# Two graph layers: gathers that skip empty slots, with a bound check and a word per slot in the mask

**Profiler page.** How to read it: one execution, slowest core, us unless ns; L and a number is a source line. 1 busy time by engine, 2 the same in 40 slices (tenths; PEclk the granted TensorE clock), 3 DMA queues, 4 the chain that set the end, 5 groups by cost and what they waited for, 6 DMA issues and landing times. The chain is left out here.

```text
span 2168.5 us, 83511 instructions
## 1 busy us (share of the span) xinstructions
PE 2000.2 (92%) x33551; PEld 1614.8 (74%) x33551; DVE 1305.1 (60%) x2535; ACT 1086.6 (50%) x1532; POOL 750.9 (35%) x753
## 2 busy tenths in 40 slices
PE   3896999999999598988969999999999999999698
PEld 1455888888888343444548999999999999999554
DVE  4654333333332358777747777777777777777544
ACT  2662222222222333222147888888888888888411
POOL 1000000000000005999955555555555555555100
PEclk9998999999999799999979999999999999999899
DMA  5005444434441462232279999999999999999384
GB/s 179 0 0 214 149 177 157 145 145 169 168 147 68 109 170 83 86 110 84 74 258 303 311 313 314 318 322 322 317 317 315 310 315 314 317 319 322 112 293 155
DMA packets 170311, 450.08 MB, mean 208 GB/s; under 512 B 58803, under 2 KB 62900, under 8 KB 166134
## 3 DMA queue, kind: packets, MB, share of 16 engines
q0 software_dynamic: 64912, 266.50, 36.1%
q1 hardware_dynamic: 100998, 119.64, 17.2%
q10 hardware_dynamic: 4320, 62.92, 7.6%
HBM read 396.49 MB, written 52.50 MB: 207 GB/s over the span
## 5 line engine op out<-in xcount | busy, mean ns | idle before, releaser
L1736 POOL DMA_INDIRECT gt_kv<-key_value_rows,all_key_at x448 | 477.4, 1066 | 442.9 <-PE gt_psO L1806 421.1
L602 PE MATMUL ga_psO<-l_emx,ga_colsT 128*128 128x260 f16 x4096 | 473.9, 273 | 0.0
L1834 ACT ACTIVATE gt_kT<-gt_psK 128x1024 f16<-128x1024 f16 x448 | 456.0, 1018 | 14.6 <-PE gt_psK L1772 14.5
L602 PEld LDWEIGHTS ga_psO<-l_emx,ga_colsT 128*128 128x128 bf16 x4096 | 386.7, 97 | 54.7
L1924 DVE TENSOR_TENSOR gt_plo<-gt_e,gt_phi 128x512 f16<-128x512 f32 x544 | 376.7, 692 | 80.4 <-DVE gt_phi L1921 9.7
L1841 ACT ACTIVATE gt_e<-gt_psS 128x512 f32<-128x512 f32 x544 | 325.5, 598 | 182.0 <-PE gt_psS L1792 181.2
L1804 PE MATMUL gt_psO<-gt_kv,gt_phi 128*128 128x65 f16 x3584 | 376.2, 193 | 3.2 <-DVE gt_plo L1924 0.9
L1792 PEld LDWEIGHTS gt_psS<-gt_q,gt_kT 128*128 128x128 f16 x8704 | 328.3, 98 | 65.9 <-issue 1.8
L1805 PE MATMUL gt_psO<-gt_kv,gt_phi 128*128 128x64 f16 x3584 | 376.6, 195 | 0.8 <-issue 0.8
L1806 PE MATMUL gt_psO<-gt_kv,gt_plo 128*128 128x65 f16 x3584 | 375.2, 192 | 0.4 <-issue 0.4
L1792 PE MATMUL gt_psS<-gt_q,gt_kT 128*128 128x64 f16 x8704 | 343.6, 193 | 0.6 <-issue 0.6
(11 more groups left out here) (194 smaller groups left out, 2024.4 us busy)
## 6 DMA issues: line engine op xcount, KB each, us to landing
ga_rows<-in_adj ACTq DMA_DIRECT2D x30, 2048.0 KB, 7.6
key_value_rows<-pj_row SPq DMA_DIRECT2D x32, 514.0 KB, 3.1
gt_q<-query_tiles SPq DMA_DIRECT2D x128, 128.0 KB
l0v_xm<-in_x SPq DMA_DIRECT2D x8, 1024.0 KB
ga_xt<-in_x SPq DMA_DIRECT2D x32, 256.0 KB
x<-ga_x SPq DMA_DIRECT2D x32, 256.0 KB
pj_h<-x SPq DMA_DIRECT2D x8, 1024.0 KB
query_tiles<-pj_query SPq DMA_DIRECT2D x64, 128.0 KB, 2.5
```

Source lines behind the costliest of these rows:

```text
L602: mm = nc.tensor.matmul(psO[:, k, b, 0:sh.GC], colsT[:, k, j * P:(j + 1) * P], emx[:, j, q, b * sh.GC:(b + 1) * sh.GC], start=j == 0 and q ...
L1736: nc.gpsimd.indirect_dma_start(out=kv[:, j, :], out_offset=None, in_=rowD, in_offset=bass.IndirectOffsetOnAxis(ap=key_at[:, T, j:j + 1], a ...
L1834: nc.scalar.activation(kT[:, j % KEYS, :], psK[:, j % 2, :], ACT.Copy).then_inc(keys_ready, 1)
```

**Starting point.**

| what | us |
|---|---|
| median of 3 runs | 2170.5 (2168.97 to 2171.15) |
| the profiled execution, its own time | 2170.1 |
| span of its trace | 2168.5 |
| TensorE matmuls busy (share of span) | 2000.2 (92%) |
| VectorE busy | 1305.1 (60%) |
| ScalarE busy | 1086.6 (50%) |
| GpSimd busy | 750.9 (35%) |
| gathers (GpSimd, 448 of them) | 477.4 busy, 1066 ns each; 442.9 idle before them |
| projection matmuls in `project` (780 of 128x512) | 179.6 busy, 1.5 idle before them |
| gather queue: 64,912 packets, 266.50 MB | 36.1% of 16 engines' span |

**Computes.**

```python
h = maximum(layernorm(x), 0)
q, k, v = (einsum('nd,hdk->hnk', h, W) for W in (Wqs, Wks, Wvs))     # 8 heads of 64
scores = einsum('hqk,hmk->hqm', q, k) / 8 + 0.01*eye - 1e16*(1 - max(adj, eye))
att = softmax(scores, -1)
x = x + einsum('hqm,hmk,hko->qo', att, v, Wo)
```

**Change tried.** Places that no key takes get a number beyond the bound (N), and the indirect DMA, now with a bound check, leaves them out; the place then keeps what an earlier tile put there. In the first tile they keep the row of zeros. So that old adjacency bits don't count, `project` writes a word per slot place (all ones where a key is, else 0), and the mask takes the bits through an AND with that word, in one more VectorE operation per slot group, with a wait between it and the next. Naming the keys of a tile takes two more VectorE operations, and a wait.

```diff
--- before.py
+++ after.py
@@ -1201,6 +1201,7 @@
         hot = s.sb("hot", [P, 4, E, P], F16)
         key_code = s.sb("key_code", [P, NT, E], F16)
         own = s.sb("own", [P, len(OWN), NT], F16)
+        beyond = s.sb("beyond", [P, 2, SL], F32)
         psT = s.ps("psT", [P, 2, 512])
         psP = s.ps("psP", [P, 4, 512])
         psI = s.ps("psI", [P, 2, 512])
@@ -1240,6 +1241,7 @@
         picks_ready = s.sem("picks_ready")
         slotted = s.sem("slotted")
         named = s.sem("named")
+        empty = s.sem("empty")
         block = s.block()
 
         LAST = NGR * OUTS - 1
@@ -1604,7 +1606,10 @@
 
                 dve.wait_ge(slotted, T + 1)
                 of = psI[:, T % 2, :]
-                nc.vector.tensor_scalar(key_at[:, T, :], of[:, 0:SL], float(N // 2), None, ALU.add).then_inc(named, 1)
+                nc.vector.tensor_scalar(c.taken[:, T, :], of[:, 0:SL], 0.0, 65535.0, ALU.not_equal, ALU.mult)
+                nc.vector.tensor_scalar(beyond[:, T % 2, :], of[:, 0:SL], 0.0, 0.0 if T == 0 else float(2 * N), ALU.is_equal, ALU.mult).then_inc(empty, 1)
+                dve.wait_ge(empty, T + 1)
+                nc.vector.scalar_tensor_tensor(key_at[:, T, :], of[:, 0:SL], float(N // 2), beyond[:, T % 2, :], ALU.add, ALU.add).then_inc(named, 1)
                 nc.vector.tensor_copy(own_at[:, T, :], of[:, SL:SL + len(OWN)]).then_inc(named, 1)
 
             low_weights(1, 0)
@@ -1670,6 +1675,7 @@
     with ExitStack() as ctx:
         s = Scope(nc, ctx, "gt")
         kv = s.sb("kv", [P, SL, sh.RW], F16)
+        bit = s.sb("bit", [P, SL, BW], U16)
         word = s.sb("word", [P, SL, P], U16)
         mask = s.sb("mask", [P, SL, P], F16)
         own = s.sb("own", [P, SF + 2, P], F16)
@@ -1734,7 +1740,8 @@
                     if T > 0:
                         pool.wait_ge(applied, 2 + SL * (T - 1) + j + 1)
                     nc.gpsimd.indirect_dma_start(out=kv[:, j, :], out_offset=None, in_=rowD,
-                                                 in_offset=bass.IndirectOffsetOnAxis(ap=key_at[:, T, j:j + 1], axis=0)).then_inc(slot_in[j], 16)
+                                                 in_offset=bass.IndirectOffsetOnAxis(ap=key_at[:, T, j:j + 1], axis=0),
+                                                 bounds_check=sh.N, oob_is_err=False).then_inc(slot_in[j], 16)
             spread_bad(nc, pool, bad, bad_ready, bad_spread)
 
         @block.sync
@@ -1890,7 +1897,11 @@
                 for j in range(a, b):
                     dve.wait_ge(slot_in[j], 16 * T + 16)
                 dve.sem_inc(waited, 1)
-                of = kv[:, a:b, ds(sh.KV + T * BW + halves[0] * HW, n // 16)].bitcast(U16)
+                of = bit[:, a:b, 0:n // 16]
+                nc.vector.tensor_tensor(of, kv[:, a:b, ds(sh.KV + T * BW + halves[0] * HW, n // 16)].bitcast(U16),
+                                        c.taken[:, ds(T, 1), a:b].rearrange("p o j -> p (o j)").unsqueeze(2).broadcast_to([P, b - a, n // 16]), ALU.bitwise_and).then_inc(expanded, 1)
+                dve.wait_ge(expanded, 9 * T + 3 * r + 1)
+                dve.sem_inc(waited, 1)
                 nc.vector.tensor_tensor(word[:, a:b, q0:q0 + n].rearrange("p j (w b) -> p j w b", b=16), of.unsqueeze(3).broadcast_to([P, b - a, n // 16, 16]),
                                         c.bit_of[:].unsqueeze(1).unsqueeze(1).broadcast_to([P, b - a, n // 16, 16]), ALU.bitwise_and).then_inc(expanded, 1)
 
@@ -1898,7 +1909,7 @@
 
                 a, b, _ = REGIONS[r]
                 q0, n = columns_of(r)
-                dve.wait_ge(expanded, 6 * T + 2 * r + 1)
+                dve.wait_ge(expanded, 9 * T + 3 * r + 2)
                 dve.sem_inc(waited, 1)
                 nc.vector.tensor_scalar(mask[:, a:b, q0:q0 + n], word[:, a:b, q0:q0 + n], 0.0, MASKED, ALU.is_equal, ALU.mult).then_inc(expanded, 1)
 
@@ -1906,7 +1917,7 @@
 
                 q0, n = columns_of(r)
                 first, last = owns_of(r)[0], owns_of(r)[-1]
-                dve.wait_ge(expanded, 6 * T + 2 * r + 2)
+                dve.wait_ge(expanded, 9 * T + 3 * r + 3)
                 dve.sem_inc(waited, 1)
                 m = mask[:, OWN[first]:OWN[last] + 1, q0:q0 + n]
                 nc.vector.tensor_tensor(m, m, own[:, first:last + 1, q0:q0 + n], ALU.add).then_inc(masked, 1)
@@ -2502,6 +2513,7 @@
         c.bit_of = s.sb("bit_of", [P, 16], U16)
         key_at = s.sb("key_at", [P, NT, sh.SL], I32)
         own_at = s.sb("own_at", [P, NT, len(sh.OWN)], F32)
+        c.taken = s.sb("taken", [P, NT, sh.SL], U16)
         fits = s.sb("fits", [P, NT], F32)
         c.mask_ident = s.sb("mask_ident", [P, P], F16)
         c.diag_mask = s.sb("diag_mask", [P, P], F16)
```

**Forecast.** TensorE was taken to bound the kernel where the change acts. The first AND (0.4 us), the last two namings (about 0.5 us each) and 1 us for the other namings gave about +2.5 us: 2173 us, range 2167 to 2185.

**Outcome.** The edit hardly moved the run time (+0.41%).

The kernel with the change took 2178.74 us (median of 5 runs, 2177.91 to 2182.23) against 2170.5 us (2168.97 to 2173.43): a ratio of 1.0041, 95% interval 1.0027 to 1.0056. It is 8.2 us slower. The profiled execution took 2178.49 us, with a span of 2177.0 us.

The account below looks back on a forecast made before the run.

Parts of the forecast that it names:

- Fewer rows bring next to no gain: Gathered attention: fetching an estimated tenth of 266 MB less only gives the gathers more slack, since TensorE releases them.
- The naming in the projection: Projection: 30 namings add some 15 us to VectorE, busy for 173 of 250 us; 1 us of it counted.
- The hand-over to the gathered attention: End of the projection: the last two tiles' naming lies on the path, about 0.5 us each.
- The AND: Gathered attention: 0.4 us on the path in the first tile; later nearly all vanishes in VectorE's waits for TensorE.
- the strongest way to slower: Tile starts, behind the previous division: TensorE runs out of split probabilities, losing 0.4 us in 31 tiles, 12 us; 2185 us.

**Why the prediction was right in its range and too low in its sum.**

The prediction was 2173 us, within 0.2% of before, from an estimated +2.5 us; the kernel took 2178.74 us and is 8.2 us slower. It lies in the forecast range of 2167 to 2185 us, but the loss is over three times the forecast one. That it was not larger still is in part luck: in the traces the projection and the gathered attention together grew by 12.4 us, and 4.6 us that the prediction did not have went the other way.

**Fewer rows bring next to no gain: right.** The gathers moved 5.4% less (a tenth was estimated), and TensorE, not the gathers, sets the pace of the gathered attention. Measured from one tile's division to the next, the usual tile there (the steady tile) took 28.78 us with the change, and the same with the bound check kept and nothing to skip; thirty tiles took 865.4 and 866.5 us.

**The naming in the projection was counted as 1 us; this step failed most.** It was argued that VectorE, busy for 173 of 250 us, would hide nearly all of it. The mean was the wrong measure. The projection makes its outputs in groups of twelve, and at the start of a group VectorE is the engine that TensorE waits for. The naming itself was cheaper than estimated: it held VectorE for 0.43 us in place of 0.15, where 0.5 us more was assumed. But three namings stand ahead of the sixth group's features. TensorE stood 3.35 us there in place of 2.10, and its granted clock was at the lower of its two levels, 1.2 in place of 2.4 GHz, for the matmuls behind it: twenty of them took 6.64 us in place of 4.00. The projection grew from 327.3 to 333.8 us. That this is the naming was shown both ways: put alone into the kernel before it gave 333.6 us, and with the rest of the change but the old naming it was 327.2 us. One group agrees that its place is what matters: with the namings moved behind the features the stand there was 2.21 us and the clock stayed up. That run alone doesn't prove it: a buffer came free later elsewhere, the kernel was slower all the same, and TensorE's waits ahead of that group may have let VectorE catch up. The Trainium skill, in TensorE: Matmul & The Clock Gate, section "Part 1: The HAM clock gate (the "warmup" mystery)", says that the clock passes through a gate with a half and a full rate, set by how busy the engine has recently been; the two traces agree, with 2.75 and 4.67 us for the same twelve matmuls.

**The hand-over to the gathered attention was counted as 1 us for the last namings: too much.** From the last projected output to the first apply it took 28.8 us in place of 28.7.

**The AND was counted as 0.4 us, once, since VectorE has slack in the gathered attention: wrong in place.** VectorE has slack on average (it had waited 83.4 us for TensorE), but not at a tile's start, where the division of the tile before, the AND, the mask and the first splits follow one another. The steady tile took 28.78 us in place of 28.67, about 3.3 us over 30 tiles. Without the AND it took 28.65 us, and with the AND but no bound check 28.71, so the loss is that of the two together. ScalarE's exponential, which needs the buffer that the split frees, waited for VectorE about once per tile, 20.8 us in all: 14.2 without the check, 2.6 without the AND, and not at all in the kernel before (all between 1200 and 2040 us). TensorE itself shows a wait for the split only twice (1.6 us), so the way from ScalarE's wait to the 0.11 us is argued and not shown. This is the place that the prediction named as the strongest way to slower; it assumed 0.4 us a tile and 12 us, and the measured 0.11 us is a quarter of that.

**The bound check itself was not in the sum.** It costs in two ways. With it GpSimd's pause at every hundredth gather is 4.31 us from gather to gather, in place of 3.28 without, and some gathers come too late for the next tile's mask: two tiles took 29.6 and 29.8 us. Taking the check off removed both. Two such tiles cost about 1.9 us over the steady tile. And VectorE was busy for 1336.0 us with the check and 1325.7 without, for the same operations, which takes from its slack as the AND does.

**Something went the other way, unforeseen.** The stretch ahead of the projection, in which the change does no work, ended 4.6 us earlier in the trace of the change. The kernel before, traced twice, ended it at 768.3 and 768.0 us; with nothing but the change's small tile added, unused, it ended at 766.3 us. The cause is not settled.

The main cause of the 8.2 us, then, is VectorE's longer work in two places where other engines wait for it: the naming, +6.5 us in the projection's trace, of which 2.64 us are slower matmuls at one group's start alone, and the AND with the bound check, +5.9 us in the gathered attention's trace, 5.4 of them in the thirty tiles between the first division and the 31st (1.9 in the two tiles whose gathers came late), against -4.6 us in the first stretch. In these thirty tiles (860.0 us before) the AND without the check cost 1.6 us and the check without the AND 1.2, so about half of the 5.4 us comes only where both are there. In medians the naming alone cost 3.3 us (in a program that also has the small tile and its earlier start), and the AND with the bound check alone 6.1 us. The second figure holds a rhythm slower than the change's own (28.89 us a tile), so the split between the two is known only to some microseconds.

**What to carry to other kernels.**

An engine's mean slack does not price an added operation; the wait that ends at that engine does. Look for the points where the busiest engine waits for the one that gets the work, and count the operations queued ahead of that point. Where TensorE already stands for some microseconds, a little more can also lower its clock for the matmuls that follow: here 1.25 us more standing was followed by 2.64 us more in the next twenty matmuls. Two additions that each lengthened the same engine's work cost 1.6 and 1.2 us alone here, and 5.4 us together. And before moving such work behind the wait, see which buffer it frees.

**What the runs showed of the hardware that was not expected.**

- A row that the bound check leaves out still makes a packet: 64,912 packets on the gather queue with and without skipping, with 266.50 and 252.20 MB.
- GpSimd pauses at every hundredth gather: 3.27 us from one gather to the next before, 4.31 us with the bound check, whether rows are skipped or not, in place of some 1.9 us (at the last of the four pauses 4.18 and 5.20 us).
- The bound check on GpSimd's gathers lengthened VectorE's work: 10.3 us more busy time for the same operations, with the AND (1336.0 against 1325.7 us) and without it (1320.3 against 1310.0).
- A cast on VectorE is not longer for lying within a gather's issue: in the trace of the change, between 1160 and 2010 us, 61 casts wholly within an issue took 0.42 us on average, and 149 with no issue beside them 0.43; the 204 during which an issue ended took 0.46 us on average. Why is open. The Trainium skill, in SBUF — State Buffer, section "SBUF: two separate sides", says that VectorE, in some of its operations, and GpSimd share a pair of ports that whichever starts first holds for its whole instruction while the other waits; the casts within an issue show no such wait, and whether they are operations of that kind no run here shows.
- The same operations ran at 28.78 and at 28.89 us a tile in two programs that differ only ahead of that stage.
